# Normalisation on ScalarE, an output scale folded into the weights, and input statistics placed earlier, in a retention and feed-forward kernel

### What does this kernel compute?

```python
# x: (8, 1024, 128), worked in 8 blocks of 128 tokens by the kernel
x = x + attn(layernorm(x))
x = x + ffn(layernorm(x))

def attn(x):                                   # 2 layers
    for i in range(2):
        p = layer_norm(x, ln1_g[i], ln1_b[i]) @ proj_w[i] + proj_b[i]
        q, k, v, xo = split(p, 4)              # 16 heads of 8
        ret = ((q @ k.T) * D) @ v              # D[n, m] = gamma**(n-m), n >= m
        x = x + (ret * silu(xo)) @ reto_w[i] + reto_b[i]
        h = layer_norm(x, ln2_g[i], ln2_b[i])
        x = x + gelu(h @ ffn1_w[i] + ffn1_b[i]) @ ffn2_w[i] + ffn2_b[i]
    return layer_norm(x, lnf_g, lnf_b)

def ffn(x):
    w = (weights >= 0) * 2 - 1
    return clip((x @ w.T) * scale + bias, -100, 100)
```

### Which lines change?

ScalarE normalises into `Z1` and, in layer 0, into `X`: an activation with the factor as its scale and minus mean times factor as its bias. VectorE writes minus the mean (`minus1`), GpSimd multiplies it by the factor (`nm1`). On ScalarE the first norm stands after the spreading of the values, the input tile between the second and the third Gelu. The output scale is multiplied into the sign weights once; what VectorE did with the scale it now does with the bias, and GpSimd's addition of the bias is gone. Where the next turn starts from the input, its statistics stand ahead of the feed-forward's addition.

```diff
@@ scalar @@
+            def scaled(dst, src, part):
+                for t in range(TILES):
+                    ins = nc.scalar.activation(dst[:, t, :], src[:, t, :], IDENTITY,
+                                               bias=nm1[:, part, t:t + 1], scale=rs1[:, part, t:t + 1])
+                return ins
+
+            def first_normalise(r):
+                act.wait_ge(nm1_ok, r.count(1, 1))
+                if r.past():
+                    act.wait_ge(z1_t, r.count(1, 0))
+                scaled(Z1, X[r.stream] if r.layer else xin[r.stream], 0).then_inc(z1_ok, 1)
+
+            def input_normalise(r):
+                if r.layer == 0:
+                    act.wait_ge(nm0_ok, r.group(1, 1))
+                    scaled(X[r.stream], xin[r.stream], X0_PART).then_inc(x0_ok, 1)
...
                 if has_f:
-                    for n in range(HC):
-                        gelu(n)
+                    gelu(0)
+                    gelu(1)
+                if has_r:
+                    input_normalise(r)
+                if has_f:
+                    gelu(2)
+                    gelu(3)
...
                     for c in range(CHUNKS):
                         spread_values(c)
                     if not r.final:
+                        first_normalise(r.after(1))
                         z1_high(r.after(1))
@@ vector @@
+            def opposite(dst, mv):
+                nc.vector.tensor_scalar(dst[:, :], mv[:, :, 0], -1.0, None, ALU.mult)
...
                     statistics(xin[st], st1, mv1, ln1, lambda k: r.count(4, k))
+                    opposite(minus1, mv1)
                     shifted(vv1[:, X0_PART, :], mv1)
...
-            def first_normalise(r):
-                dve.wait_ge(rs1_ok, r.count(1, 1))
-                if r.past():
-                    dve.wait_ge(z1_t, r.count(1, 0))
-                src = X[r.stream] if r.layer else xin[r.stream]
-                normalise(Z1, src, mv1, rs1[:, 0, :]).then_inc(z1_ok, 1)
-
-            def input_normalise(r):
-
-                if r.layer == 0:
-                    dve.wait_ge(rs0_ok, r.group(1, 1))
-                    normalise(X[r.stream], xin[r.stream], mv1, rs1[:, X0_PART, :]).then_inc(x0_ok, 1)
...
-                def scale_last():
+                def last_bias():
                     dve.wait_ge(signed, tail.group(1, 1))
-
-                    nc.vector.tensor_tensor(YS[:, :, :], by_tile(F[1][:, :]), over_tiles(row[:, ROW_SC, :]),
-                                            ALU.mult).then_inc(ys_ok, 1)
+                    if tail.past_groups():
+                        dve.wait_ge(yc_ok, tail.group(1, 0))
+                    nc.vector.tensor_tensor(YB[:, :, :], by_tile(F[1][:, :]), over_tiles(row[:, ROW_BI, :]),
+                                            ALU.add).then_inc(yb_ok, 1)
...
-                if has_r:
-                    input_normalise(r)
                 if fin is not None:
                     final_norm()
...
+                from_input = has_r and not r.final and r.after(1).layer == 0
+                if from_input:
+                    first_norm(r.after(1))
                 if has_f:
                     add_feed_forward()
                 if has_r:
-                    if not r.final:
+                    if not r.final and not from_input:
                         first_norm(r.after(1))
                     mask(2)
                     mask(3)
-                    if not r.final:
-                        first_normalise(r.after(1))
                     apply_gates()
...
+            nc.vector.tensor_tensor(ws[:, :], ws_pm[:, :], row[:, ROW_SC, :], ALU.mult).then_inc(prep, 1)
@@ gpsimd @@
+            def shift(part, ready, value, done):
+                pool.wait_ge(ready, value)
+                nc.gpsimd.tensor_tensor(nm1[:, part, :], minus1[:, :], rs1[:, part, :], ALU.mult).then_inc(done, 1)
+
             def first_root(r):
+                if r.past():
+                    pool.wait_ge(z1_ok, r.count(1, 0))
                 inverse_root(rs1[:, 0, :], vv1[:, 0, :], ln1, r.count(4, 4), rs1_ok)
+                shift(0, rs1_ok, r.count(1, 1), nm1_ok)
                 if r.layer == 0:
+                    if r.past_groups():
+                        pool.wait_ge(x0_ok, r.group(1, 0))
                     inverse_root(rs1[:, X0_PART, :], vv1[:, X0_PART, :], ln1, r.count(4, 4), rs0_ok)
+                    shift(X0_PART, rs0_ok, r.group(1, 1), nm0_ok)
...
                 def output():
-                    pool.wait_ge(ys_ok, tail.group(1, 1))
-                    add_row(YB, YS, ROW_BI).then_inc(yb_ok, 1)
                     pool.wait_ge(yb_ok, tail.group(1, 1))
```

More of the change, by code:

```diff
@@ L131, in retention_ffn @@
         ws_ge = sb("ws_ge", [P, WIDTH])
+        ws_pm = sb("ws_pm", [P, WIDTH])
         ws = sb("ws", [P, WIDTH])
@@ L146, in retention_ffn @@
         X0_PART = 1
-        vv1, rs1 = sb("vv1", [P, 2, TILES]), sb("rs1", [P, 2, TILES])
+        vv1, rs1, nm1 = (sb(n, [P, 2, TILES]) for n in ("vv1", "rs1", "nm1"))
+        minus1 = sb("minus1", [P, TILES])
         vv2, vv3, vv4, rs2, rs3, rs4 = (sb(n, [P, TILES]) for n in ("vv2", "vv3", "vv4", "rs2", "rs3", "rs4"))
@@ L152, in retention_ffn @@
         z4_t = sb("z4_t", [P, GROUP])
-        Y3, YG, YS, YB, YC = (sb(n, [P, TILES, WIDTH]) for n in ("Y3", "YG", "YS", "YB", "YC"))
+        Y3, YG, YB, YC = (sb(n, [P, TILES, WIDTH]) for n in ("Y3", "YG", "YB", "YC"))
         U3 = [sb(f"U3{s}", [P, TILES, WIDTH]) for s in range(STREAMS)]
@@ L184, in retention_ffn @@
         prep_pool = sem("prep_pool")
-        rs0_ok = sem("rs0_ok")
+        rs0_ok, nm0_ok, nm1_ok = sem("rs0_ok"), sem("nm0_ok"), sem("nm1_ok")
         rs1_ok, rs2_ok, rs3_ok, rs4_ok = (sem(f"rs{n}_ok") for n in range(1, 5))
@@ L201, in retention_ffn @@
             sem(n) for n in ("ln3", "y3_ok", "yg_ok", "u3_ok", "ln4", "z4_ok", "z4_tt", "z4_tok"))
-        signed, ys_ok, yb_ok, yc_ok, out_ok, xrb_ok = (
-            sem(n) for n in ("signed", "ys_ok", "yb_ok", "yc_ok", "out_ok", "xrb_ok"))
+        signed, yb_ok, yc_ok, out_ok, xrb_ok = (
+            sem(n) for n in ("signed", "yb_ok", "yc_ok", "out_ok", "xrb_ok"))
         ident = con[:, C_ID:C_ID + P]
@@ L207, in retention_ffn @@
         PARAMS_IN = 16 * 5
-        PREP_W, PREP_B, PREP_ALL = 1, 3, 10
+        PREP_W, PREP_B, PREP_ALL = 1, 3, 11
         PREP_POOL = 2 * 3
@@ L357, in ffn1 @@
                             if tail is not None:
-                                pe.wait_ge(ys_ok, tail.group(1, 1))
+                                pe.wait_ge(yb_ok, tail.group(1, 1))
                         if n >= 2:
@@ L391, in z4_transposes @@
                     if not has_f:
-                        pe.wait_ge(ys_ok, tail.group(1, 0))
+                        pe.wait_ge(yb_ok, tail.group(1, 0))
                     transposes(F[1], Z4).then_inc(z4_tt, 1)
@@ L638, in _ @@
             act.dma_start(w2[:, :, :, :], ffn2_w.rearrange("l (c p) n -> p l c n", p=P)).then_inc(params, 16)
+            first_normalise(Turn(0, 0))
             z1_high(Turn(0, 0))
@@ L679, in shifted @@
                 return nc.vector.tensor_scalar(dst, mv[:, :, 1], EPS, None, ALU.add)
+            def opposite(dst, mv):
+                nc.vector.tensor_scalar(dst[:, :], mv[:, :, 0], -1.0, None, ALU.mult)
             def first_norm(r):
                 st = r.stream
+                if r.past():
+                    dve.wait_ge(nm1_ok, r.count(1, 0))
                 if r.layer == 0:
+                    if r.past_groups():
+                        dve.wait_ge(nm0_ok, r.group(1, 0))
                     dve.wait_ge(x_in[st], r.step(16, 16))
                     statistics(xin[st], st1, mv1, ln1, lambda k: r.count(4, k))
+                    opposite(minus1, mv1)
                     shifted(vv1[:, X0_PART, :], mv1)
@@ L882, in output @@
                 def output():
-                    dve.wait_ge(ys_ok, tail.group(1, 1))
-                    add_row(YB, YS, ROW_BI).then_inc(yb_ok, 1)
                     dve.wait_ge(yb_ok, tail.group(1, 1))
@@ L901, in play @@
                     if tail is not None:
-                        scale_last()
+                        last_bias()
                     if lst is not None:
@@ L961, in _ @@
             first_norm(Turn(0, 0))
-            first_normalise(Turn(0, 0))
             def split_weights(w, gain, w_g, w_h, w_l, before):
@@ L987, in _ @@
             dve.wait_ge(prep, 5)
-            nc.vector.tensor_scalar(ws[:, :], ws_ge[:, :], -1.0, None, ALU.add).then_inc(prep, 1)
+            nc.vector.tensor_scalar(ws_pm[:, :], ws_ge[:, :], -1.0, None, ALU.add).then_inc(prep, 1)
+            dve.wait_ge(prep, 6)
+            nc.vector.tensor_tensor(ws[:, :], ws_pm[:, :], row[:, ROW_SC, :], ALU.mult).then_inc(prep, 1)
             split_weights(w1, COL_G2, w1_g, w1_h, w1_l, 2)
```

### What did one profiled run look like?

One profiled execution on the slowest core, in us unless ns is written; L12 is line 12 of the kernel. 1 busy time (PEld: TensorE's weight loads), 2 busy tenths in 40 slices (PEclk: granted clock), 3 DMA queues, 4 the chain that ended last, 5 costly groups with the idle time before them and its releaser, 6 DMA issues.

```text
span 818.0 us, 34704 instructions
## 1 busy us (share of the span) xinstructions
PE 742.6 (91%) x15040; PEld 622.9 (76%) x15040; DVE 682.7 (83%) x2197; ACT 423.0 (52%) x946; POOL 345.8 (42%) x356
## 2 busy tenths in 40 slices
PE   4899999999989998999989999899989999999973
PEld 3777887878877787877778778777878777778752
DVE  6676699897989889797987989988798888979746
ACT  2366654545565554566445466445546655455610
POOL 6221235353635435353552634445262444526241
PEclk9699999999999999999999999999999999999985
DMA  4000000010000000000000000000000000000000
GB/s 159 3 28 3 2 4 3 3 29 3 28 3 3 28 4 28 3 2 29 27 4 3 29 3 28 4 2 28 3 29 3 2 28 2 29 3 16 2 15 26
DMA packets 19479, 13.34 MB, mean 16 GB/s; under 512 B 768, under 2 KB 18560, under 8 KB 19328
## 3 DMA queue, kind: packets, MB, share of 16 engines
q1 hardware_dynamic: 17600, 9.54, 3.8%
q10 hardware_dynamic: 1728, 1.59, 0.6%
HBM read 6.93 MB, written 4.19 MB: 14 GB/s over the span
## 4 chain that ended last, share of the span: by engine, by line
PE 58%; DVE 28%; issue 7%; ACT 4%; POOL 2%; DMA 1%; DVEq 0%; ACTq 0%; POOLq 0%
PE R L415 13%; PE F L457 12%; DVE Z L673 8%; PE RET L446 4%; PE F L295 4%; ACT z_h L535 3%; DVE st L651 3%; DVE kx L791 3%; PE RET L437 3%; PE F L303 3%; PE R L299 3%; DVE S L825 3%; PE F L296 3%; PE F L299 3%; PE R L303 2%
## 5 line engine op out<-in xcount | busy, mean ns | idle before, releaser
L1001 POOL TENSOR_TENSOR rs<-vv,power 128x4 f32<-128x4 f32 (+1 forms) x144 | 124.9, 892 | 403.7 <-DVE vv L679 338.7
L415 PEld LDWEIGHTS R<-q_in,kx 32*128 32x128 f32 x4096 | 126.7, 191 | 37.7 <-issue 31.9
L586 ACT COPY vx<-vt 32x128 f32<-32x128 f32 x512 | 150.6, 294 | 8.6 <-DVE hbias L724 3.0
L535 ACT ACTIVATE z_h<-F 128x512 fp32r<-128x512 f32 x64 | 38.0, 594 | 215.8 <-PE F L303 215.8
L415 PE MATMUL R<-q_in,kx 32*128 32x64 f32 (+1 forms) x4096 | 136.7, 276 | 10.6 <-DVE half_state L807 8.6
L825 DVE TENSOR_TENSOR S<-R,con 128x768 f32<-128x768 f32 x128 | 116.5, 951 | 30.4 <-PE R L415 29.5
L457 PE MATMUL F<-w,hid 128*128 128x128 f32 x1024 | 122.8, 278 | 0.8 <-ACT hid L601 0.8
L457 PEld LDWEIGHTS F<-w,hid 128*128 128x128 f32 x1024 | 116.7, 192 | 2.7 <-ACT hid L601 1.5
L601 ACT ACTIVATE hid<-F,f1bias 128x512 f32<-128x512 f32 x128 | 84.6, 686 | 51.2 <-PE F L299 50.9
L997 POOL TENSOR_TENSOR X<-X,row 128x512 f32<-128x512 f32 x64 | 82.2, 1284 | 23.9 <-DVE Z L673 23.9
L303 PE MATMUL F<-con,Z 128*128 128x128 f32 x320 | 51.5, 284 | 27.4 <-DVE Z L673 26.6
(11 more groups left out here) (110 smaller groups left out, 1382.5 us busy)
## 6 DMA issues: line engine op xcount, KB each, us to landing
xin<-x_dram SPq DMA_DIRECT2D x16, 256.0 KB, 3.3
out_dram<-OUT SPq DMA_DIRECT2D x16, 256.0 KB, 2.4
w<-ffn_w_dram ACTq DMA_DIRECT2D x2, 512.0 KB, 7.1
wp<-proj_w_dram ACTq DMA_DIRECT2D x1, 512.0 KB, 4.8
row<-rows_dram SPq DMA_DIRECT2D x1, 512.0 KB, 9.0
con<-consts_dram SPq DMA_DIRECT2D x1, 418.0 KB, 5.2
wo_in<-reto_w_dram SPq DMA_DIRECT2D x1, 128.0 KB, 6.1
ws_in<-sign_w_dram SPq DMA_DIRECT2D x1, 64.0 KB, 6.5
```

What stands on the lines that cost most here:

```text
L415: mm = nc.tensor.matmul(R[g][:, at:at + w], kx[quad(g), t * CHUNKS + c, :, :], q_in[quad(g), t, c * CHUNK:c * CHUNK + w], start=True, stop ...
L586: ins = nc.scalar.copy(vx[j * CHUNK:(j + 1) * CHUNK, :, c, :, j * DH:(j + 1) * DH], v[:, :, :, j, :])
L1001: nc.gpsimd.tensor_tensor(dst, src, power[:, 0:dst.shape[1]], ALU.pow).then_inc(done, 1)
```

### How fast was the old version?

| | us |
|---|---|
| median of three runs | 818.81 |
| the profiled execution: time | 819.8 |
| the profiled execution: span | 818.0 |
| PE busy | 742.6 (91%) |
| DVE busy | 682.7 (83%) |
| ACT busy | 423.0 (52%) |
| POOL busy | 345.8 (42%) |
| chain that ended last | PE 58%, DVE 28%, issue 7%, ACT 4%, POOL 2% |

### Faster or slower?

New time over old: 0.9695, so faster.

The changed kernel takes 793.49 us (median of four runs, 792.60 to 796.42) against 819.15 us; the ratio is 0.9695, 95% interval 0.9645 to 0.9745. The profiled execution took 794.09 us, its span is 792.3 us, 25.7 us less than before.

The account below looks back on a forecast made before the run. TensorE was taken to bind nearly everywhere, VectorE once per group of four turns, before a fresh input. From 819 us, minus 21 us (3.0 us in each of seven turns), plus 4 us for ScalarE: 802 us, range 792 to 812.

Parts of the forecast that it names:

- its main step: Turns before a fresh input: TensorE's 1.83 us wait for VectorE's four first-norm normalisations goes, in seven turns.
- Three other terms of its sum: Slow clock, 1.2 us in each of seven turns; ScalarE's delay, 4 us; folded scale, within 2 us either way.
- the clock: Stretch after the pause before a fresh input: back at full clock, 1.2 us saved in each of seven turns.
- The fear that they would hold the transposes in every turn: ScalarE's normalisations late behind value copies: transposes held some 0.6 us, 31 times, clock still dropping; about 826 us, slower 0.04.
- the term that was missed: Scale folded into the weights: saves GpSimd 1.3 us per group, eases VectorE a little; within 2 us either way.
- The cost on ScalarE: Input normalisation between second and third Gelu: delays the second feed-forward product about 0.5 us, eight times, 4 us.

### Why was the prediction right, and where its terms were not?

The prediction was 802 us, range 792 to 812; the measured 793.49 us lie in the range near its lower end. The gain has two causes: the first norm on ScalarE ended a wait of TensorE for VectorE (16.4 us alone), and the folded scale took away an addition on GpSimd that had slowed VectorE (10.6 us alone). The forecast had the first, its main step, and not the second. Three other terms of its sum did not, and their errors nearly cancelled: 7.2 us too much for the clock stood beside 8.6 us that the forecast had at nothing. That the sum came near is in part luck.

**The main cause, as forecast.** In the turn that carries the final norm and stands before a fresh input, VectorE was the last to be ready: TensorE stood 0.8 to 1.9 us before the transposes of the first norm. The change takes this wait away by letting ScalarE normalise. With the first norm on ScalarE alone, and nothing else of the change, the kernel took 803.29 us instead of 819.68 us, 16.4 us less, and TensorE's waits for the normalised tiles of VectorE fell from 26.6 us in 21 times to 9.0 us in 5. The forecast took 1.83 us in seven turns, 12.8 us; in the trace before, the waits of this kind between the start and the end of the kernel sum to 13.8 us, and after the change to nothing. The two sums agree in part by luck. The seven turns have 10.6 us (0.79, 1.85, 1.85, 1.83, 1.85, 1.10 and 1.28), and 3.2 us lie in eight other turns, 0.2 to 0.7 us each, where the forecast said that TensorE binds and nothing is to be gained. The turns with a final norm that stand before a result of the first layer gained 1.0 us each (17.59 to 16.59 us from the feed-forward's high part to the next first-norm one); 0.66 us of that is the scores' wait, told below.

ScalarE was in time as forecast, though on another path: not the copies ahead of it set its start, but the bias from GpSimd, for which it waited 2.32 us in the turn that was looked at. GpSimd's product for it took 0.20 us, where the forecast had put 0.4 us. The four normalisations took 1.65 us and ended 0.8 us ahead of the transposes. The fear that they would hold the transposes in every turn did not come true: after the change TensorE waits for ScalarE's `Z` once, at the start.

Of one such normalisation the trace shows 479 ns in the median and 0.39 us from one to the next ((1.65 - 0.48) / 3). The Trainium skill, "ScalarE: Activation LUTs", section "What ACT_TABLE_LOAD costs", gives 186 ns plus 0.833 ns a column, about 93 ns more for each of bias and scale given by partition, and an overlap of some 93 ns; for 128 columns that is an estimate of 479 ns and 386 ns, and the trace agrees.

**The clock: the term that was over-sized.** The forecast read one slow stretch after one pause (the granted clock 0.63 over 4.6 us, 1.2 us lost) and charged it to all seven such turns, 8.4 us. The trace before has it in one of them. In the six others, pauses of 0.8 to 1.9 us were followed by a granted clock of 1.00 and 6.1 us instead of 7.35 us from one high part to the next. Three of them, and the one slow one (stretch, its us, busy us (xcount) of PE, PEld, DVE, ACT, POOL, then the granted clock, DMA share, GB/s):

```profile
227.30:233.90 6.60, 6.55 (x84) 4.98 (x87) 5.61 (x25) 3.80 (x6) 2.09 (x3) 1.00 0.00 1
323.10:329.70 6.60, 6.55 (x83) 4.97 (x86) 5.61 (x25) 3.80 (x6) 2.09 (x3) 1.00 0.01 2
419.40:426.00 6.60, 6.59 (x62) 5.54 (x63) 4.68 (x22) 2.66 (x4) 1.38 (x2) 0.74 0.01 2
517.30:524.00 6.70, 6.63 (x73) 5.05 (x77) 5.71 (x24) 3.71 (x6) 2.01 (x3) 1.00 0.02 4
```

So this term was 1.2 us and not 8.4 us. One slow window was read, and it was the exception.

**The folded scale: the term that was missed.** The forecast said that the scale folded into the weights would matter by 2 us at most, either way, as it spares an engine off the path. Alone it made the kernel 10.6 us faster (809.05 us). GpSimd's 1.3 us addition ran beside VectorE's third expanded key and stretched it from 0.48 to 1.30 us; the product `half_state` stands behind that key on VectorE, and TensorE's scores wait for `half_state`: 0.66 us in 13 turns, 8.6 us. The row stood in the trace before (TensorE's waits for `half_state`, 8.6 us), and the forecast didn't follow it to its cause. The kernel that has only the first norm on ScalarE took 803.29 us; with the same work on GpSimd, but the addition started after the keys, it took 796.05 us, and this wait was gone. So it is the running side by side that cost the time, not GpSimd's load.

The Trainium skill, "SBUF — State Buffer", section "Who interferes with whom", says that VectorE and GpSimd share a pair of ports as an exclusive lock, that a VectorE `tensor_scalar` can take it in its two-port modes, and that whoever comes second waits for the whole instruction of the other. The stretched key ended 0.3 us after GpSimd's addition in the trace before (403.93 and 403.64 us), which agrees; that the lock is what holds it, no run here shows.

**The cost on ScalarE: forecast 4 us, measured none.** The input tile's normalisation stands between the second and the third Gelu. The forecast let its 1.3 us push the second pair of Gelus, with 0.88 us idle there, and so the second feed-forward product, by 0.5 us in eight turns; it stands between Gelus in fifteen. With that normalisation put back on VectorE and all else changed, the kernel took 793.91 us, against 793.49 us. Of the two kinds of turn that hold it, the one before a fresh input took 16.50 us without it and 16.58 us with it, the other 16.65 and 16.72 us. Two things absorb most of the delay: the last Gelu had ended 0.23 us before the product started, and 0.05 us with the normalisation; and a later second pair ran closer together (1.24 us instead of 1.39 us, with no wait for its input):

```profile
418.24 1.64 ACT L541 ACTIVATE X<-xin,nm,rs 128x128 f32<-128x128 f32 x4
419.79 1.24 ACT L620 ACTIVATE hid<-F,f1bias 128x512 f32<-128x512 f32 x2
```

**What the forecast left out.** The start became 2.3 us shorter, where VectorE's first four normalisations had taken 4.17 us beside GpSimd and take 1.65 us on ScalarE; and the end 3.0 us, of which 0.7 us is the output's one operation less and 2.3 us are the last feed-forward's first product, which took 7.6 us from its high part to the next product at a granted clock of 0.57 before, and 5.3 us at 1.00 after. The latter is in this pair of profiles, and other traces say that it comes and goes: the same stretch took 6.4 us, part of it at the lower clock, with the folded scale alone and with the two main parts together, and 5.3 us with the first norm on ScalarE alone. What sets it stays open.

In sum, in us: forecast -12.8 for the wait, -8.4 for the clock, +4 for ScalarE, 0 for the folded scale, together -17. The spans show -13.8 for the wait, -8.6 for the scores' wait, -1.2 for the clock in the middle (these make 23.6 of which 20.4 us show there; TensorE's idle times put down to issue rose from 5.0 to 7.0 us in that part, which is most of the rest), and -5.3 at start and end.

### What carries over to other kernels?

Move work off an engine where another engine's wait ends on it, and judge each part by that wait: two of the four parts gave all that could be measured, and taking 16 us more off VectorE in a place where nobody waited gave nothing. Look at an operation whose time differs between its calls (0.48 and 1.30 us for the same key): find what the engine beside it was doing, and remove or move that, even where that engine itself is idle half of the time. Before a slow stretch is charged to every repetition, measure the same stretch in the others.

### What did the runs show that was not expected?

- Operations of VectorE took 2.6 times as long and more beside GpSimd's: the expanded key 1.30 us instead of 0.48 us, the product `gate` 1.76 us instead of 0.68 us (both inputs in SBUF), four normalisations from SBUF 3.02 us, or 4.17 us at the start, instead of 1.1 us. GpSimd lost less, and only in some: its last addition took 1.57 us in the mean before and 1.32 us after, and the bias addition rose from 1.29 us to 1.78 us (medians) when it was started beside the decayed queries and `gate`.
- TensorE pauses of 0.8 to 1.9 us, once in about 96 us of dense work, were followed by the lower clock in one case of seven (0.63 over 4.6 us, after a pause of 1.83 us); three others of 1.85 us were followed by 1.00.
